# Layer 0 without a GpSimd group, and a last half chunk of layers 1 and 2 in two TensorE passes

## What was changed

Layer 0's chunk 6 is no p group of GpSimd but a fourth s group, of one chunk; VectorE multiplies it behind the rest of the third group and takes its lo behind the sum of direct2, and ScalarE rounds it as the last of layer 0. In layers 1 and 2 the half chunk 19, with chunk 18, goes from a p group to the last s group, and chunks 16 and 17 go to GpSimd (in layer 2 as two groups of one chunk). Both halves of chunk 19 now hold the same products, and w_lo of it holds the rounded weights in its lower and the rest of the weights in its upper half, so that it takes two products instead of three. The ring of split products has five groups. The gathers behind the dropped GpSimd step are issued behind the fourth. In the first tile one d group of layer 1 becomes an s group, the d group list of layer 0 takes chunk 6, and the direct half of layer 1 is written before layer 2's first rounding. The weights of the last layers are loaded into the idle half of x0_pairs, behind the first three roundings of the last tile.

```diff
@@ -41,6 +41,10 @@
 CHUNKS0 = -(-FIELDS * (FIELDS + 1) // 2 // P)
+HALF_CHUNK = CHUNKS - 1
 QUAD = 4
@@ -59,17 +63,17 @@
-GROUPS = [[("s", 0, 2), ("s", 2, 2), ("p", 6, 1), ("s", 4, 2)],
+GROUPS = [[("s", 0, 2), ("s", 2, 2), ("s", 4, 2), ("s", 6, 1)],
           [("s", 0, 2), ("p", 2, 2), ("s", 4, 2), ("p", 6, 2), ("s", 8, 2), ("s", 10, 2),
-           ("p", 12, 2), ("s", 14, 2), ("p", 18, 2), ("s", 16, 2)],
+           ("p", 12, 2), ("s", 14, 2), ("p", 16, 2), ("s", 18, 2)],
           [("s", 0, 2), ("p", 2, 2), ("s", 4, 2), ("p", 6, 2), ("s", 8, 2), ("p", 10, 2),
-           ("s", 12, 2), ("p", 14, 2), ("p", 18, 2), ("s", 16, 2)]]
+           ("s", 12, 2), ("p", 14, 2), ("p", 16, 1), ("p", 17, 1), ("s", 18, 2)]]
 WIDE = 2
-FIRST_GROUPS = [[("d", 0, 2), ("d", 2, 2), ("d", 4, 2), ("p", 6, 1)],
-                [("d", 0, 2), ("d", 4, 2), ("p", 2, 2), ("d", 8, 2), ("p", 6, 2), ("s", 10, 2),
-                 ("p", 12, 2), ("s", 14, 2), ("p", 18, 2), ("s", 16, 2)]]
+FIRST_GROUPS = [[("d", 0, 2), ("d", 2, 2), ("d", 4, 2), ("d", 6, 1)],
+                [("d", 0, 2), ("d", 4, 2), ("p", 2, 2), ("s", 8, 2), ("p", 6, 2), ("s", 10, 2),
+                 ("p", 12, 2), ("s", 14, 2), ("p", 16, 2), ("s", 18, 2)]]
 WHOLE = [[(c, k) for what, c, k in groups if what == "d"] for groups in FIRST_GROUPS]
@@ -86,10 +90,12 @@
 S_START = -W[1]
-SPLIT_RING = 4
+assert all(of_kind("s", layer)[-1] == (HALF_CHUNK + 1 - WIDE, WIDE) for layer in (1, 2))
+SPLIT_RING = 5
 PSUM_RING = 2
 PLAIN_RING = 5
-assert P_TILE % PLAIN_RING == 0 and S == [3, 6, 5]
+assert P_TILE % PLAIN_RING == 0 and S_TILE % SPLIT_RING == 0 and S == [4, 6, 5] and PL == [0, 4, 6]
 EARLY_QUADS = 2
@@ -101,10 +107,10 @@
-GATHERS_AFTER = [(1, 2), (2, 3), (3, 4), (4, 5), (5, GJ)] + [(GJ, GJ)] * (P_TILE - 5)
+GATHERS_AFTER = [(1, 2), (2, 3), (3, 4), (4, GJ)] + [(GJ, GJ)] * (P_TILE - 4)
 CARRY = 1
 FIRST_GATHERS = 4
-FIRST_GATHERS_AFTER = [(4, 4), (4, 4), (4, 4), (4, 6), (6, GJ)] + [(GJ, GJ)] * (P_TILE - 5)
+FIRST_GATHERS_AFTER = [(4, 4), (4, 4), (4, 4), (4, GJ)] + [(GJ, GJ)] * (P_TILE - 4)
 assert len(GATHERS_AFTER) == len(FIRST_GATHERS_AFTER) == P_TILE
@@ -147,15 +153,17 @@
...
-        wt1_sb = sb("wt1_sb", [P, 2, H1])[:, :, :]
-        wt2_sb = sb("wt2_sb", [P, H1 // P, H2])[:, :, :]
+        spare = x0_pairs[:, TILES % 2]
+        wt1_sb = spare[:, 0:2, :]
+        wt2_sb = spare[:, 2:4, :].rearrange("p a (b n) -> p (a b) n", n=H2)
...
@@ -294,7 +303,16 @@
             def load_quad(t, parity, q):
-                load_chunks(t, parity, QUAD * q, QUAD, quad_in[parity][q])
+                if q < QUADS - 1:
+                    load_chunks(t, parity, QUAD * q, QUAD, quad_in[parity][q])
+                    return
+                load_chunks(t, parity, QUAD * q, QUAD - 1, quad_in[parity][q])
+                a = x0_dram[t, 0]
+                sp.dma_start(x0_pairs[:, parity, HALF_CHUNK, :],
+                             bass.AP(tensor=a.tensor,
+                                     offset=a.offset + (QUAD_ROW[q] + STEP * (HALF_CHUNK % QUAD)) * N,
+                                     ap=[[0, P // HALF], [N, HALF], [1, N]])
+                             ).then_inc(half_in[parity], 16)
             store(0, 0, 0)
@@ -351,9 +369,8 @@
                 c, k = of_kind("p", layer)[i]
-                xk = x0_other if layer == 0 else xk_sb
                 nc.gpsimd.tensor_tensor(plain[:, plain_buffer(g), 0:k, :], x0_pairs[:, parity, c:c + k, :],
-                                        over_chunks(xk[:, parity, :], k), ALU.mult).then_inc(plain_ready, 1)
+                                        over_chunks(xk_sb[:, parity, :], k), ALU.mult).then_inc(plain_ready, 1)
             def gather_tile(odd, count=GJ):
@@ -363,10 +380,6 @@
             gather_tile(1)
-            pool.wait_ge(other_in[0], OTHER_INC)
-            for i in range(PL[0]):
-                pool.wait_ge(quad_in[0][of_kind("p", 0)[i][0] // QUAD], QUAD_INC)
-                multiply(0, i, i - PL[0], 0)
             pool.wait_ge(rows_numbered, 3)
@@ -375,31 +388,22 @@
                 quads = at(pool, half, QUAD_INC, QUAD_INC)
-                next_quads = at(pool, half, QUAD_INC, QUAD_INC * (1 + parity))
-                next_other = at(pool, half, OTHER_INC, OTHER_INC * (1 + parity))
                 first = isinstance(t, int) and t == 0
...
                 steps = [(1, i) for i in range(PL[1])]
-                if not is_last(t):
-                    steps += [(0, i) for i in range(PL[0])]
                 steps += [(2, i) for i in range(PL[2])]
...
                         pool.wait_ge(quad_in[parity][of_kind("p", 1)[i][0] // QUAD], quads)
-                    if layer == 0 and not i:
-                        pool.wait_ge(other_in[1 - parity], next_other)
-                    if layer == 0:
-                        pool.wait_ge(quad_in[1 - parity][of_kind("p", 0)[i][0] // QUAD], next_quads)
                     if carries and n == P_TILE - 1:
...
                         pool.wait_ge(plain_used, p + (n + 1 - PLAIN_RING))
-                    multiply(layer, i, n, parity if layer else 1 - parity)
+                    multiply(layer, i, n, parity)
                     for j in range(*(FIRST_GATHERS_AFTER if first else GATHERS_AFTER)[n]) if gathers else ():
@@ -432,6 +436,8 @@
                     last = nc.scalar.copy(w_hi[layer][:, i, 0:k, :], w_sb[layer][:, c:c + k, :])
+                if layer:
+                    last = nc.scalar.copy(w_lo[layer][0:HALF, i, k - 1, :], w_sb[layer][0:HALF, HALF_CHUNK, :])
                 last.then_inc(w_rounded, 1)
...
@@ -518,16 +524,16 @@
                 before = (t - 1) if isinstance(t, int) else act.snap(t - 1)
-                if is_last(t):
-                    for out, source in ((wt1_sb, wt1[0:2 * P, :].rearrange("(c p) n -> p c n", p=P)),
-                                        (wt2_sb, wt2.rearrange("(c p) n -> p c n", p=P)),
-                                        (wt3_sb[:, :], wt3), (bt2_sb[:, :], bt2)):
-                        load(out, source, mlp_loaded)
                 for i in range(W[1] if isinstance(t, int) and t == 0 else 0, S[1]):
...
                         evacuate2(before, 1 - parity, s)
+                        if is_last(t):
+                            for out, source in ((wt1_sb, wt1[0:2 * P, :].rearrange("(c p) n -> p c n", p=P)),
+                                                (wt2_sb, wt2.rearrange("(c p) n -> p c n", p=P)),
+                                                (wt3_sb[:, :], wt3), (bt2_sb[:, :], bt2)):
+                                load(out, source, mlp_loaded)
                     if i == 3 and not is_last(t):
@@ -538,8 +544,12 @@
                     g += S[0]
+                at_once = isinstance(t, int) and t == 0
                 if not is_last(t):
                     evacuate(1, t, parity, s + S[1])
+                    if at_once:
+                        evacuate_direct(1, parity)
                 else:
@@ -552,7 +562,7 @@
                     round_group(2, i, s, g + i, parity)
-                    if i == 0 and not is_last(t):
+                    if i == 0 and not at_once and not is_last(t):
                         evacuate_direct(1, parity)
...
@@ -601,8 +610,14 @@
                 for i, (c, k) in enumerate(of_kind("s", layer)):
-                    last = nc.vector.tensor_tensor(w_lo[layer][:, i, 0:k, :], w_sb[layer][:, c:c + k, :],
-                                                   w_hi[layer][:, i, 0:k, :].bitcast(F32), ALU.subtract)
+                    whole_chunks = k - (c + k > HALF_CHUNK)
+                    last = nc.vector.tensor_tensor(w_lo[layer][:, i, 0:whole_chunks, :],
+                                                   w_sb[layer][:, c:c + whole_chunks, :],
+                                                   w_hi[layer][:, i, 0:whole_chunks, :].bitcast(F32), ALU.subtract)
+                if layer:
+                    last = nc.vector.tensor_tensor(w_lo[layer][HALF:P, i, k - 1, :], w_sb[layer][0:HALF, HALF_CHUNK, :],
+                                                   w_hi[layer][0:HALF, i, k - 1, :].bitcast(F32), ALU.subtract)
                 last.then_inc(w_split, 1)
@@ -610,8 +625,10 @@
                     dve.wait_ge(lo_ready, s + (g + 1 - PSUM_RING))
-                nc.vector.tensor_tensor(split[:, psum_buffer(g), 0:k, :], x0_pairs[:, parity, c:c + k, :],
-                                        over_chunks(xk_ps[parity][:, :], k), ALU.mult).then_inc(split_ready, 1)
+                x = parity if layer else 1 - parity
+                nc.vector.tensor_tensor(split[:, psum_buffer(g, parity), 0:k, :], x0_pairs[:, x, c:c + k, :],
+                                        over_chunks(xk_ps[x][:, :], k), ALU.mult).then_inc(split_ready, 1)
             def rest(layer, i, s, g, parity):
...
@@ -671,20 +688,22 @@
                     dve.wait_ge(quad_in[parity][of_kind("s", 1)[i][0] // QUAD], quads)
+                    if i == S[1] - 1:
+                        dve.wait_ge(half_in[parity], quads)
```

(37 more changed lines are left out.)

## What the kernel has to compute

```python
def _L0_rec_ref(inputs, w0, w1, w2, b0, b1, b2):      # inputs: 512 x 39 fields x 16, float32, from 39 tables
    x0 = xk = inputs
    direct = []
    for idx, (W, b) in enumerate([(w0, b0), (w1, b1), (w2, b2)]):
        z = jnp.einsum('bhd,bkd,hks->bsd', x0, xk, W) + b[None, :, None]   # s = 128
        z = jax.nn.relu(z)
        if idx != 2:
            xk = z[:, :64, :]
            direct.append(z[:, 64:, :])
        else:
            direct.append(z)
    return jnp.sum(jnp.concatenate(direct, axis=1), axis=-1)

h = jnp.concatenate([logit, dense_ctx], axis=1)
h = jnp.maximum(h @ W_top1 + b_top1, 0.0)
h = jnp.maximum(h @ W_top2 + b_top2, 0.0)
y = h @ W_top3
```

## Where the time went without the edit

| | before |
|---|---|
| median of 3 runs | 630.21 us (629.53 to 630.35) |
| the profiled execution | 630.02 us, span 627.8 us |
| TensorE busy | 611.6 us, 97% |
| VectorE busy | 544.2 us, 87% |
| GpSimd busy | 516.2 us, 82% |
| ScalarE busy | 350.3 us, 56% |
| mean granted TensorE clock | 0.997 |

### Profiler output for the unedited kernel

How to read it: one execution, slowest core, us unless ns; L and a number is a source line. 1 busy time by engine, 2 the same in 40 slices (tenths; PEclk the granted TensorE clock), 3 DMA queues, 4 the chain that set the end, 5 groups by cost and what they waited for, 6 DMA issues and landing times.

```text
span 627.8 us, 7352 instructions
## 1 busy us (share of the span) xinstructions
PE 611.6 (97%) x2040; PEld 385.1 (61%) x2040; DVE 544.2 (87%) x504; ACT 350.3 (56%) x444; POOL 516.2 (82%) x324
## 2 busy tenths in 40 slices
PE   4899999999999999999999999999999999999998
PEld 1545666666666666666666666666766666666553
DVE  1467999989899998989899998989899998989552
ACT  4335656565565647465565657566565656556323
POOL 6686989989898988989898998989898998749160
PEclk9899999999999999999999999999999999999999
DMA  9769562818264462917354371917445281902000
GB/s 224 231 219 331 177 205 88 292 30 319 62 211 150 149 226 53 327 28 288 93 178 178 119 261 39 336 34 254 127 153 203 86 293 28 319 32 69 0 0 0
DMA packets 75244, 100.63 MB, mean 160 GB/s; under 512 B 15809, under 2 KB 30657, under 8 KB 75234
## 3 DMA queue, kind: packets, MB, share of 16 engines
q1 hardware_dynamic: 65536, 94.57, 43.8%
q10 hardware_dynamic: 4578, 4.66, 2.6%
q0 software_dynamic: 5120, 1.29, 1.8%
HBM read 94.10 MB, written 6.39 MB: 160 GB/s over the span
## 4 chain that ended last, share of the span: by engine, by line
PE 92%; DMA 2%; POOL 1%; issue 1%; ACT 1%; DVE 1%; SPq 0%; ACTq 0%; DVEq 0%
PE acc L764 41%; PE acc L773 31%; PE acc L778 15%; PE acc L756 2%; POOL gathered L346 1%; PE split L848 1%; PE acc L794 1%; DMA x_pairs<-x_scratch 1%; PE split L785 1%; DMA gathered<-tables,rows_now 1%; DMA x_scratch<-gathered 0%; ACT xk_sb L464 0%; DVE split L613 0%; DMA x_other<-x_scratch 0%; DMA ids_sb<-ids 0%
## 5 line engine op out<-in xcount | busy, mean ns | idle before, releaser
L355 POOL TENSOR_TENSOR plain<-x_pairs,xk_sb 128x1024 f32<-128x1024 f32 x144 | 341.4, 2397 | 45.1 <-ACT xk_sb L464 44.2
L459 ACT CAST prod_hi<-split 128x1024 fp32r<-128x1024 f32 x218 | 221.2, 1015 | 190.7 <-DVE split L613 179.7
L764 PE MATMUL acc<-plain,w_plain 128*128 128x512 f32 x608 | 284.1, 592 | 0.0
L613 DVE TENSOR_TENSOR split<-x_pairs,xk_ps 128x1024 f32<-128x1024 f32 x218 | 256.6, 1222 | 24.1 <-ACT xk_ps L464 20.0
L622 DVE TENSOR_TENSOR prod_lo<-split,prod_hi 128x1024 fp32r<-128x1024 f32 x218 | 262.3, 1223 | 11.8 <-ACT prod_hi L459 11.3
L773 PE MATMUL acc<-prod_hi,w_lo 128*128 128x512 f32 x436 | 229.0, 525 | 2.3 <-ACT direct L464 1.1
L346 POOL DMA_INDIRECT gathered<-tables,rows_now x160 | 154.0, 963 | 39.3 <-issue 34.6
L773 PE MATMUL acc<-prod_hi,w_hi 128*128 128x512 f32 x436 | 171.4, 393 | 0.0
L764 PEld LDWEIGHTS acc<-plain,w_plain 128*128 128x128 f32 x608 | 114.7, 189 | 89.4 <-issue 78.2
L778 PE MATMUL acc<-prod_lo,w_hi 128*128 128x512 f32 x436 | 135.0, 391 | 0.1
L773 PEld LDWEIGHTS acc<-prod_hi,w_lo 128*128 128x128 f32 x436 | 82.1, 188 | 50.2 <-issue 35.6
(11 more groups left out here) (41 smaller groups left out, 101.4 us busy)
## 6 DMA issues: line engine op xcount, KB each, us to landing
x_pairs<-x_scratch SPq DMA_DIRECT2D x78, 1024.0 KB, 7.1
x_scratch<-gathered SPq DMA_DIRECT2D x16, 360.0 KB, 2.7
gathered<-tables,rows_now POOLq DMA_INDIRECT x160, 4.3
x_other<-x_scratch SPq DMA_DIRECT2D x32, 80.0 KB
x_pairs<-x_scratch SPq DMA_DIRECT2D x4, 512.0 KB, 5.2
x_other<-x_scratch SPq DMA_DIRECT2D x16, 96.0 KB
wt_sb<-wt ACTq DMA_DIRECT2D x2, 512.0 KB, 4.2
x_scratch<-gathered SPq DMA_DIRECT2D x16, 30.0 KB, 2.5
```

The source lines that it names most:

```text
L355: nc.gpsimd.tensor_tensor(plain[:, plain_buffer(g), 0:k, :], x0_pairs[:, parity, c:c + k, :], over_chunks(xk[:, parity, :], k), ALU.mult). ...
L459: nc.scalar.copy(prod_hi[:, buf, 0:k, :], split[:, psum_buffer(g), 0:k, :]).then_inc(hi_ready, 1)
L613: nc.vector.tensor_tensor(split[:, psum_buffer(g), 0:k, :], x0_pairs[:, parity, c:c + k, :], over_chunks(xk_ps[parity][:, :], k), ALU.mult ...
L764: last = nc.tensor.matmul(out, w_plain[layer][:, g, j, :], plain[:, slot, j, :], start=start, stop=(n == len(groups) - 1 and j == k - 1))
```

## Expected

The loop from VectorE through ScalarE and back was to bound a tile at 36.2 us: 8.4 us over 14 periods, plus 0.6 in the first tile, less about 1.5 at the end, about +7.5, giving 637.7 us, range 630.5 to 641.

## On the chip

Slower: a run takes 1.5% more time than it did.

| | before | after |
|---|---|---|
| median | 630.00 us | 638.56 us (638.01 to 640.71) |
| ratio | | 1.015, 95% interval 1.0136 to 1.0164 |
| span of the profiled execution | 627.8 us | 636.4 us |
| TensorE busy | 611.6 us, 97% | 605.7 us, 95% |
| VectorE busy | 544.2 us, 87% | 565.3 us, 89% |

The account below looks back on a forecast made before the run.

Parts of the forecast that it names:

- That TensorE gains 0.65 us a tile and that this is lost: TensorE, each tile: 0.19 us less in layer 0 and 0.23 in each half chunk, to 35.0 us; VectorE pays for it.
- That the loop from VectorE through ScalarE and back bounds a tile: Steady tiles: VectorE waits on ScalarE's rounding and relus; 36.2 us a tile, 0.6 above TensorE's old pace, 8.4 over 14 periods.
- the detour: Multiply's end at 199.43 to layer 2's start at 201.4: rounding about 0.6 and relus 1.31 us, taken as 2.0 more.
- That without the loop a tile would take 35.4 us: Steady tiles: rounding and relus hide behind VectorE's work, 33.7 + 1.2 + 0.5 = 35.4 us, time 626 us; chance of faster 0.13.
- The first tile: First tile: the earlier direct write adds about 0.6 us.
- The end: Last tiles: TensorE's smaller lag behind VectorE and its shorter work give back about 1.5 us.

## Looking back

### Why the prediction was right in time and direction, and where its terms were off

**The main cause.** The change made the kernel 8.6 us slower, most of it through the order of one VectorE instruction: 14 steady tiles lost 5.8 us, the first tile 3.7, and the end gave back 0.9. ScalarE rounds the new one-chunk group of layer 0 before it writes layer 1's output for VectorE, and VectorE multiplies that group last, behind the rest of the third group. So VectorE waits for ScalarE, which has just waited for VectorE. With the multiply alone moved one instruction ahead, the same work took 630.5 instead of 638.6 us, and a tile 35.44 instead of 36.03 us. That kernel still starts layer 2 of its first tile 3.3 us late; it only draws level with the kernel before, as its tiles are 0.2 us shorter than the old 35.66.

**That TensorE gains 0.65 us a tile and that this is lost.** Forecast: one product of 0.23 us in each half chunk and 0.19 us in layer 0, to 35.0 us a tile. The two half chunks alone gave 35.66 - 35.21 = 0.45 us a tile and 625.1 us in all. That is 2 x 0.227, as forecast. The 0.19 us of layer 0 could not be seen in any run, as VectorE bound each one that had the new group; TensorE's busy time fell from 611.6 to 605.7 us while the time rose.

**That the loop from VectorE through ScalarE and back bounds a tile.** Right in its mechanism: ScalarE's idle time before its rounding ends with VectorE's multiply, its relus follow without a wait, and VectorE then stands idle 0.52 us. Its size was the mis-sized term. Forecast were 36.2 us a tile, rounded up to 0.6 us above the old pace, and 8.4 us in 14 tiles; measured were 36.03 us, 0.37 above the old pace, and 5.8 us in 14 tiles, the first of which took 0.9 us longer than before instead of 0.37. Most of the difference is rounding up. The forecast's own terms for the detour, a rounding of 0.6 and relus of 1.31 us, make 1.91 and not 2.0, and 33.69 + 1.91 + 0.53 = 36.13 us, 0.47 above the old pace or 6.6 us in 14 tiles. The detour measured 1.86 us from the end of the multiply to the start of layer 2 (204.74 to 206.60), as the relus start 0.48 us behind the start of the 512-column rounding. Since the new bound is only 0.37 us above the old one, a tenth of a microsecond too much is about a quarter of the loss.

**That without the loop a tile would take 35.4 us.** Given as the way to the other side, at 626 us. With the multiply moved, the tile took 35.44 us, and the kernel 630.5 us, equal to before within its interval. The 626 us was missed by the first tile, 3.3 us late, and by the tile behind it, which took 38.0 us.

**The first tile.** Forecast was 0.6 us, for ScalarE's reordered write of the direct half alone. Measured was 3.7 us in absolute time and 4.6 us from layer 1's first product to layer 2's. This step failed. The write comes only behind layer 2's first product, and there it cost VectorE about 0.1 us: from layer 2's first multiply to its third took 5.31 us in the first tile and 5.23 in a later one. What made the tile late had no term in the sum. Of the 4.6 us, 2.7 are VectorE's own work, 20.1 instead of 17.4 us: one more group of layer 1 that must be split, and the new group of layer 0, which was counted for the 14 tiles behind the first only. Another 1.2 are its two waits in the round trip through ScalarE (0.65 and 0.52 us), and 0.7 are longer waits for loads and store, 4.8 instead of 4.1 us.

The loads matter more than these 0.7 us say. With the half chunk's part of the change alone, whose VectorE work in the first tile is as before, that tile took 24.5 instead of 21.5 us, and 2.9 of these 3.0 us are VectorE's waiting. The DMA that reads 64 rows twice moved about 51 GB/s with 0.16 of the 16 engines busy, and the store of the next tile's rows stood behind it: the store landed 9.0 instead of 4.0 us after layer 1's first product. The rule in the Trainium skill, "DMA: Bandwidth & Descriptors", section "Rules for kernel authors", is that an outermost dimension of size c below 16, such as a leading repeat of c copies, keeps the whole DMA on at most c engines. By this rule, with c = 2, the estimate is 2 of 16, or 0.125; the trace's 0.16 is near it. Issued as two DMAs of 64 rows, the engines were busy 0.49 of the same stretch, and the store landed 2.8 us earlier. With the store issued first as well, the first tile took 23.6 instead of 26.1 us and the kernel 636.6 us, so that this part of the loss is worth about 2 us.

**The end.** Forecast were 1.5 us given back by TensorE's shorter lag and work in the last tiles; measured were 0.9 us, from VectorE's last start of layer 2 that follows a layer 0 to the end of the span.

The sum of 637.7 us came within 0.9 us of the measured 638.6 by luck, because the errors met: the 14 tiles were forecast 2.6 us too large, the first tile 3.1 us too small, and the gain at the end 0.6 us too large. The direction and the loop that bounds the steady tile were not luck.

### What to carry to other kernels

Where two engines hand work to and fro, look at what an engine does last before it asks the other for something, and put what the other must do first ahead of it: one instruction earlier gave back 8 us here. Work taken from a bound engine is worth nothing beyond the point at which the next one binds: price the second engine's tile, its waits for the third included, before moving work to it, and price the first tile by itself, where another engine or a load may set the pace. A load that repeats a few large blocks should not have the repeat as its outermost dimension, above all ahead of a transfer that something waits for.

### What the runs showed of the hardware that was not expected

A DMA of 256 KB whose outermost dimension was a repeat of two held the 16 DMA engines to 0.16 of their time and about 51 GB/s; the loads in the stretch before moved 351 GB/s. Issued as two DMAs of 64 rows, the same bytes left 0.49 busy, at 113 GB/s, in the same window. TensorE's granted clock was 1.00 through the first tile before the change, where it waited 1.14 us at the start of layer 2. After the change it waited 3.11 us there (65.36 us is the start behind the wait), and its clock was then 0.60, toward the lower of its two levels of 1.2 and 2.4 GHz, from 64 to 68 us and back at 0.98 in the next 4 us (timeline of TensorE and windows of the kernel after):

```profile
65.36 0.76 PE L796 MATMUL acc<-prod_hi,w_lo 128*128 128x512 f32 x1 [3.11 <-ACT prod_hi L465]
```

```profile
64.00:68.00 4.00, 2.64 (x6) 2.15 (x7) 3.32 (x4) 2.11 (x3) 4.00 (x2) 0.60 0.13 47
68.00:72.00 4.00, 4.00 (x13) 2.34 (x12) 4.00 (x5) 3.07 (x4) 4.00 (x3) 0.98 0.01 1
```

With the multiply moved, TensorE waited 2.41 us there, the clock was 0.54 and 0.61 in the same two windows, and the next tile took 38.0 us instead of 35.44, the only one in which ScalarE's relus of layer 1 waited for TensorE (1.53 us). That the low clock makes up these 2.5 us is likely, but no run took it away.
